# One block of attention and gated FFN on eight cores: order of work at three seams and at the end

### Which function is being tuned?

```python
def reference(x, attention weights, w_gate, w_up, w_down):      # x: [16, 2048, 1024]
    # attention: windowed local heads and pooled latent heads, mixed by a gate
    gate = sigmoid(local @ gl_w + remote_h @ gr_w)
    mixed = gate * local + (1.0 - gate) * remote_h
    x = layernorm(x + (mixed @ out_w + out_b))
    # FFN with ternary weights and activations rounded to 8 bits per token
    wq = round(w * scale).clip(-1, 1) / scale         # scale = 1 / mean(abs(w))
    g = silu(act_quant(x) @ wq_gate.T)
    u = act_quant(x) @ wq_up.T
    h = g * u                                          # 4096 wide
    h = act_quant(h)                                   # scale: 127 / max(abs(h)) of each token
    return layernorm(x + h @ wq_down.T)
```

### Which lines change?

- In the last attention unit VectorE does the four products of chunks 4 to 7 with the four mixings first, and the maxima and the row statistics that belong to these chunks behind them.
- ScalarE issues the first four loads of down weights ahead of the SiLU of chunk 9 of tile 0; before, that was at chunk 11. Each SiLU from chunk 12 on still stands behind the conversion of one chunk of down weights.
- Tile 0's last maxima are split into one of chunks 28 to 30 and one of chunk 31; its transposes stand behind chunk 0 of tile 1 on TensorE and its broadcast behind chunk 1.
- The last tile's second output half is made by token groups: 32 matmuls of one group, then the next group, each with an end of its own, and VectorE finishes a group at each end.

```diff
--- before.py
+++ after.py
@@ -827,12 +827,16 @@
     def t_gate_up(e, i, n):
         for c in range(N_EARLY if i == 0 else 0, 32):
             t_gu(e, i, c, n)
+            if i == 1 and c == 0:
+                t_chain_max(e, 0)
+            if i == 1 and c == 1:
+                t_chain_bc(e, 0)
             if i + 1 < NTILE and c in YT_PE:
                 t_yT(e, i + 1, YT_PE.index(c))
 
     def t_chain_max(e, i):
 
-        e.wait_ge(sm["v_mx"], 8 * i + 8)
+        e.wait_ge(sm["v_mx"], 8 * i + 9)
         bk = bank_s(i)
         for t in range(QG):
             mm = e.transpose(pf(bk, t * 128, (t + 1) * 128), A("mx")[:, t * 128:(t + 1) * 128],
@@ -848,37 +852,54 @@
                           A("dg")[:, t * 128:(t + 1) * 128], start=True, stop=True)
         mm.then_inc(sm["t_bc"], 1)
 
-    def t_down(e, i, n, chain):
+    def t_down(e, i, n):
 
         for p in range(2):
-            if chain:
-                bk = bank_o(i + 1) if p == 0 else bank_s(i + 1)
-            else:
-                bk = bank_o(i) if p == 0 else bank_s(i)
+            bk = bank_o(i + 1) if p == 0 else bank_s(i + 1)
             for kk in range(32):
                 if kk % 16 == 0:
                     seg = t_ring(e, n + 2 * p + kk // 16)
                 if p == 0:
                     e.wait_ge(sm["v_q2"], 32 * i + kk + 1)
                     if kk == 0:
-                        if chain:
-                            if i + 2 < NTILE:
-                                e.wait_ge(sm["a_yt"], QG * (i + 2) + QG)
-                            if i >= 1:
-                                e.wait_ge(sm["v_e1"], QG * i)
-                        else:
-                            e.wait_ge(sm["v_e0"], QG * i)
+                        if i + 2 < NTILE:
+                            e.wait_ge(sm["a_yt"], QG * (i + 2) + QG)
+                        if i >= 1:
+                            e.wait_ge(sm["v_e1"], QG * i)
                 elif kk == 0:
-                    e.wait_ge(sm["v_sxbc" if chain else "v_e1"], (i + 2) if chain else QG * i)
+                    e.wait_ge(sm["v_sxbc"], i + 2)
                 for t in range(QG):
                     mm = e.matmul(pf(bk + t), A("q2")[:, kk * 512 + t * 128:kk * 512 + (t + 1) * 128],
                                   seg[:, (kk % 16) * 512:(kk % 16 + 1) * 512],
                                   start=(kk == 0), stop=(kk == 31))
                 mm.then_inc(sm["t_dn"], 1)
-                if chain and p == 0 and kk == 7:
+                if p == 0 and kk == 7:
                     t_chain_max(e, i + 1)
-                if chain and p == 0 and kk == 27:
+                if p == 0 and kk == 27:
                     t_chain_bc(e, i + 1)
+
+    def t_down_last(e, i, n):
+
+        bk = bank_o(i)
+        e.wait_ge(sm["v_e0"], QG * i)
+        for kk in range(32):
+            if kk % 16 == 0:
+                seg = t_ring(e, n + kk // 16)
+            e.wait_ge(sm["v_q2"], 32 * i + kk + 1)
+            for t in range(QG):
+                mm = e.matmul(pf(bk + t), A("q2")[:, kk * 512 + t * 128:kk * 512 + (t + 1) * 128],
+                              seg[:, (kk % 16) * 512:(kk % 16 + 1) * 512],
+                              start=(kk == 0), stop=(kk == 31))
+            mm.then_inc(sm["t_dn"], 1)
+        bk = bank_s(i)
+        e.wait_ge(sm["v_e1"], QG * i)
+        segs = [t_ring(e, n + 2), t_ring(e, n + 3)]
+        for t in range(QG):
+            for kk in range(32):
+                mm = e.matmul(pf(bk + t), A("q2")[:, kk * 512 + t * 128:kk * 512 + (t + 1) * 128],
+                              segs[kk // 16][:, (kk % 16) * 512:(kk % 16 + 1) * 512],
+                              start=(kk == 0), stop=(kk == 31))
+            mm.then_inc(sm["t_dn"], 1)
 
     def tensor_ffn(e):
         n = 0
@@ -886,12 +907,9 @@
             t_gate_up(e, i, n)
             n += 8
             if i >= 1:
-                t_down(e, i - 1, n, True)
+                t_down(e, i - 1, n)
                 n += 4
-            else:
-                t_chain_max(e, 0)
-                t_chain_bc(e, 0)
-        t_down(e, NTILE - 1, n, False)
+        t_down_last(e, NTILE - 1, n)
 
     def tensor_prog(e):
         tensor_attention(e)
@@ -1157,8 +1175,10 @@
                         v_k(e, v + 1, 1)
                 if j == 4 and v == NU:
                     for i in range(4):
-                        v_gu(e, 0, 4 + i)
+                        v_gu_inner(e, 0, 4 + i)
                         v_mix(e, v - 1, i)
+                    for i in range(4):
+                        v_gu_rest(e, 0, 4 + i)
                 elif j == 4:
                     if old:
                         v_mix(e, v - 1, 0)
@@ -1279,6 +1299,10 @@
                         MAGIC, -MAGIC, ALU.add, ALU.add).then_inc(sm["v_q2"], 1)
 
     def v_gu(e, i, c):
+        v_gu_inner(e, i, c)
+        v_gu_rest(e, i, c)
+
+    def v_gu_inner(e, i, c):
         n = 32 * i + c
         if i >= 1 and c + 1 < 32:
             v_qmul(e, i - 1, c + 1)
@@ -1294,14 +1318,20 @@
         e.tensor_tensor(A("inner")[:, c * 512:(c + 1) * 512],
                         A("sg")[:, (c % 2) * 512:(c % 2 + 1) * 512],
                         pf(bank_s(i) + (2 * c + 1) % 4), ALU.mult).then_inc(sm["v_in"], 1)
+
+    def v_gu_rest(e, i, c):
         if i >= 1 and c + 1 < 32:
             v_qround(e, i - 1, c + 1, None)
         if i >= 2 and c % 7 == 0 and c // 7 < QG:
             v_half1(e, i - 2, c // 7, bank_s(i - 1))
         if i >= 2 and c % 7 == 2 and c // 7 < QG:
             v_norm(e, i - 2, c // 7)
-        if c % 4 == 3:
-            v_amax(e, i, c)
+        if i == 0 and c == 30:
+            v_amax(e, i, c, 28)
+        elif i == 0 and c == 31:
+            v_amax(e, i, c, 31)
+        elif c % 4 == 3:
+            v_amax(e, i, c, c - 3)
         if i < 2:
             v_y_piece(e, i + 1, c)
 
@@ -1312,10 +1342,11 @@
         for c in range(N_EARLY if i == 0 else 0, 32):
             v_gu(e, i, c)
 
-    def v_amax(e, i, c):
-
-        g = c // 4
-        src = A("inner").rearrange("p (c t) -> p t c", c=32)[:, :, c - 3:c + 1]
+    def v_amax(e, i, c, lo):
+
+        g = 8 if i == 0 and c == 31 else c // 4
+        done = 8 * i + (1 if i >= 1 else 0) + g
+        src = A("inner").rearrange("p (c t) -> p t c", c=32)[:, :, lo:c + 1]
         e.wait_ge(sm["v_in"], 32 * i + c + 1)
         if g == 0:
             if i >= 1:
@@ -1323,7 +1354,7 @@
             e.tensor_reduce(A("mx"), src, AX.X, ALU.max,
                             apply_absolute_value=True).then_inc(sm["v_mx"], 1)
         else:
-            e.wait_ge(sm["v_mx"], 8 * i + g)
+            e.wait_ge(sm["v_mx"], done)
             e.tensor_reduce(A("pm"), src, AX.X, ALU.max, apply_absolute_value=True)
             e.drain()
             e.tensor_tensor(A("mx"), A("mx"), A("pm"), ALU.max).then_inc(sm["v_mx"], 1)
@@ -1369,7 +1400,9 @@
     def v_half1(e, i, t, bk):
         o = (i % 2) * 4 + t
         y = A("yb")[:, t * 1024:(t + 1) * 1024]
-        if t == 0:
+        if i == NTILE - 1:
+            e.wait_ge(sm["t_dn"], 64 * i + 32 + t + 1)
+        elif t == 0:
             e.wait_ge(sm["t_dn"], 64 * i + 64)
         e.scalar_tensor_tensor(y[:, 512:1024], pf(bk + t), A("scale2")[:, o:o + 1], y[:, 512:1024],
                                ALU.mult, ALU.add).then_inc(sm["v_e1"], 1)
@@ -1420,9 +1453,7 @@
             v_half0(e, L, t, bank_o(L))
         for t in range(QG):
             v_half1(e, L, t, bank_s(L))
-            if t >= 1:
-                v_norm(e, L, t - 1)
-        v_norm(e, L, QG - 1)
+            v_norm(e, L, t)
 
     def vector_prog(e):
         vector_attention(e)
@@ -1612,12 +1643,12 @@
 
     def a_gu(e, i, c):
         n = 32 * i + c
+        if i == 0 and c == N_EARLY:
+            e.wait_ge(sm["t_o"], 4 * NU)
+            for m in range(4):
+                a_down_load(e, NGU + m)
         for k in down_chunk(i, c):
-            if k == NGU:
-                e.wait_ge(sm["t_o"], 4 * NU)
-                for m in range(4):
-                    a_down_load(e, k + m)
-            else:
+            if k > NGU:
                 a_down_p2(e, k - 1)
         e.wait_ge(sm["t_gu"], 2 * n + 1)
         if n >= 2:
```

### Where does the old version spend its time?

The page is one execution under the profiler, slowest core; times in us unless marked ns, Lnnn a source line. Parts: engine busy times, 40 slices in busy tenths (PEclk is TensorE's granted clock), DMA queues, the critical chain, the costliest instruction groups (busy, mean ns, idle before and its releaser), DMA issues.

```text
span 2340.3 us, 42515 instructions; the slowest of 8 cores (2327.6 to 2340.3 us)
## 1 busy us (share of the span) xinstructions
PE 2135.9 (91%) x13474; PEld 1142.4 (49%) x13474; DVE 1678.6 (72%) x2862; ACT 763.5 (33%) x1474; POOL 457.6 (20%) x576
## 2 busy tenths in 40 slices
PE   4788898998999967898999999999999999999997
PEld 3455565665666633343444444444444444444443
DVE  3688777788887886566975865866857857818764
ACT  1476666566666543143201201201201202201100
POOL 0033323454544453032000000000000000000001
PEclk9899999999999987999999999999999999999998
DMA  9867676354555463477352342342333332322323
GB/s 280 216 200 216 204 212 199 102 145 129 148 152 163 154 201 102 142 252 229 106 180 90 136 144 90 132 157 99 140 121 126 127 110 99 135 73 90 126 73 108
DMA packets 91686, 345.77 MB, mean 148 GB/s; under 512 B 10704, under 2 KB 23376, under 8 KB 77136
## 3 DMA queue, kind: packets, MB, share of 16 engines
q1 hardware_dynamic: 58896, 269.05, 34.9%
q10 hardware_dynamic: 27648, 62.93, 7.5%
q0 software_dynamic: 4928, 11.08, 3.2%
HBM read 291.18 MB, written 62.91 MB: 151 GB/s over the span
## 4 chain that ended last, share of the span: by engine, by line
PE 72%; DVE 9%; DVEq 6%; issue 5%; DMA 4%; ACT 2%; POOL 1%; ACTq 1%; SPq 0%; POOLq 0%
PE ps L822 31%; PE ps L874 19%; PE ps L503 7%; PE ps L678 4%; DMA slab<-tff 2%; PE ps L514 2%; DVE pm L1327 2%; DVEq L1065 1%; DVE d L1063 1%; PE ps L525 1%; DVEq L941 1%; PE ps L653 1%; PE ps L580 1%; PE ps L563 1%; PE ps L598 1%
## 5 line engine op out<-in xcount | busy, mean ns | idle before, releaser
L822 PE MATMUL ps<-xqT,ring 128*128 128x512 bf16 x4096 | 901.6, 381 | 20.4 <-DVE inner L1294 9.8
L822 PEld LDWEIGHTS ps<-xqT,ring 128*128 128x128 fp8e4 x4096 | 400.3, 98 | 506.3 <-issue 39.4
L1625 ACT ACTIVATE sg<-ps,mcols 128x512 f32<-128x512 f32 x256 | 175.9, 687 | 1031.7 <-PE ps L822 958.1
L874 PE MATMUL ps<-ring,q 128*128 128x512 fp8e4 x2048 | 445.4, 379 | 1.6 <-ACT xqT L1584 1.6
L1294 DVE TENSOR_TENSOR inner<-sg,ps 128x512 f32<-128x512 f32 x256 | 175.2, 684 | 199.8 <-PE ps L822 176.0
L874 PEld LDWEIGHTS ps<-ring,q 128*128 128x128 bf16 x2048 | 200.0, 98 | 241.4 <-issue 4.3
L1327 DVE TENSOR_REDUCE pm<-inner 128x512 f32<-128x2048 f32 x56 | 206.4, 3686 | 2.4 <-DVE inner L1294 2.4
L1462 ACT ACTIVATE P<-ps,nmax 128x128 bf16<-128x128 f32 x512 | 146.5, 375 | 188.0 <-DVE nmax L942 187.4
L1265 DVE TENSOR_TENSOR qt<-inner,sxbc 128x512 f32<-128x512 f32 x256 | 175.1, 684 | 4.1 <-DVE q L1278 0.5
L1278 DVE TENSOR_SCALAR q<-qt 128x512 bf16<-128x512 f32 x256 | 107.6, 421 | 89.4 <-PE ps L874 89.3
L1739 POOL TENSOR_TENSOR ors<-omv,cols 128x1 f32<-128x1 f32 x32 | 13.1, 410 | 790.7 <-DVE omv L1385 790.7
(11 more groups left out here) (153 smaller groups left out, 2517.8 us busy)
## 6 DMA issues: line engine op xcount, KB each, us to landing
ring<-tape SPq DMA_DIRECT2D x96, 1024.0 KB, 4.9
slab<-tff SPq DMA_DIRECT2D x160, 512.0 KB, 5.3
res<-xin SPq DMA_DIRECT2D x32, 512.0 KB, 5.4
y1d<-res SPq DMA_DIRECT2D x32, 512.0 KB, 5.9
ys<-y1d SPq DMA_DIRECT2D x32, 512.0 KB, 8.2
y1nd<-ys ACTq DMA_DIRECT2D x32, 512.0 KB, 2.9
dslab<-tff ACTq DMA_DIRECT2D x32, 512.0 KB, 6.2
yb<-y1nd SPq DMA_DIRECT2D x32, 512.0 KB, 7.7
```

Of the source, the lines that this page charges most:

```text
L822: mm = e.matmul(pf(bs + og % 4), seg[:, ((og % 8) * 8 + k) * 128:((og % 8) * 8 + k + 1) * 128], xqT(i)[:, k * 512:(k + 1) * 512], start=(k ...
L874: mm = e.matmul(pf(bk + t), A("q2")[:, kk * 512 + t * 128:kk * 512 + (t + 1) * 128], seg[:, (kk % 16) * 512:(kk % 16 + 1) * 512], start=(k ...
L1625: e.activation(A("sg")[:, (c % 2) * 512:(c % 2 + 1) * 512], pf(bank_s(i) + (2 * c) % 4), AF.Silu, scale=A("mcols")[:, 0:1]).then_inc(sm["a ...
```

### How fast was the old version?

| | before |
|---|---|
| median of 3 | 2344.26 us (lowest 2342.46) |
| profiled execution | 2341.87 us, span 2340.3 us on the slowest core (others from 2327.6 us) |
| TensorE matmul busy | 2135.9 us, 91% of the span |
| VectorE, ScalarE, GpSimd busy | 72%, 33%, 20% |
| chain that ended last | TensorE 72%, VectorE 9% and its queue 6%, DMA 4% |
| mean granted TensorE clock | 0.973 |

### Did it help?

Change in run time: -1.2%.

The change takes the kernel from 2344.25 us to 2315.9 us by the ratio of 0.9879 (95% interval 0.986 to 0.9899): 28.4 us, 24 to 33 by the interval. Executions that were not disturbed read 2342.5 to 2344.3 us before and 2313.5 to 2317.4 us after; the others, which lift the plain median of after to 2335.57 us, are left out of the ratio. The profiled execution of after took 2313.47 us, its cores 2304.6 to 2311.9 us.

What follows compares the result with a forecast made beforehand. TensorE was taken to bound the kernel, through idle time at three seams and the work behind its last matmul. Mixings 7 + loads 4 + chain 8 + end 9 = 28 us, giving 2316 us; predicted 2317 us, range 2308 to 2328.

Steps and rivals of the forecast that it cites:

- The mixings: Last attention unit: with the maxima behind the mixings, TensorE's 4.8 us wait and about 2 us of restart go, together 7.
- the slow restart: Behind the wait for the last mixing: 8 matmuls at 446 ns each instead of 241 ns, about 2 us to save.
- The loads: Tile 0: down weights issued two chunks earlier arrive just in time; 5 us and 2 of restart, 3 come back: 4.
- The 3 us that were to come back on the transfers: Tile 0, DMA queues busy for most of the stage: 3 us of the loads' saving return as waits for later weights.
- The chain: Seam to tile 1: idle 5.55 and 2.60 us and a slow restart go, chunk 2 loses about 2 us; net 8.
- The end: Behind the last matmul: one group of 4.9 us is left where four took 13.7 us; net 9 us.
- The way to slower: Stage 1 starves on DMA: down loads 5 us behind at six or more chunks, ending at 2347 us; over 2% slower 0.01.

### Why was the prediction right in its sum, and where a step missed?

**The measured outcome.** The kernel became 28.4 us faster (ratio 0.9879), against a forecast of 28 us and 2316 to 2317 us. The main cause is idle time of TensorE at three seams, and VectorE's work behind the last matmul, that went away: by the traces of the two kernels the mixings' seam gave 7.5 us, the rest of tile 0 (the loads) 1.9, the chain's seam 8.5 and the end 9.3. Made alone, the parts were worth 7.3 us (mixings), 4.2 us (loads), 8.2 us (chain) and 8.7 us (end), and the product of their four ratios is 0.9880, against 0.9879 for the whole. What was saved early reached the end because TensorE sets the pace of everything behind: from chunk 4 of tile 1 to the last matmul it took 1235.8 us before and 1235.9 us after.

**The mixings, forecast 7 us: right.** TensorE had waited 4.84 us for the last mixing, which stood on VectorE behind a maximum of 3.66 us and row statistics. It now finds it done. VectorE's row for that maximum in the kernel before:

```profile
946.78 3.66 DVE L1327 TENSOR_REDUCE pm<-inner 128x512 f32<-128x2048 f32 x1 [0.17 <-DVE inner L1294]
```

The forecast also counted the slow restart, and it was there: for the ten microseconds behind that wait the granted clock was 0.73; now it is 1.00 through the same work. Two rows of the view by windows, of the kernel before and of the changed one (the clock is the third figure from the end):

```profile
954.00:964.00 10.00, 9.67 (x34) 3.93 (x35) 3.59 (x6) 0.00 (x0) 0.60 (x1) 0.73 0.13 52
```

```profile
940.00:957.00 17.00, 17.00 (x80) 7.71 (x79) 12.09 (x15) 2.16 (x4) 0.33 (x2) 1.00 0.00 1
```

From the first of the output product's matmuls behind the wait to chunk 9 it took 10.0 us on the slowest core before and takes 7.6 us on that of the changed kernel; with the wait of 4.84 us that is 7.3 of the 7.5 us of the seam. The Trainium skill, in TensorE: Matmul & The Clock Gate, section "What's actually happening", says that the array's default is half of its clock (1.2 of 2.4 GHz) and that activity lifts it; the trace agrees, with 446 ns for each of the 8 matmuls behind the wait against 236 ns (1.89 us for 8) without it.

**The loads, forecast 4 us: alone they were worth 4.2 us, but the step's mechanism and its terms missed, and that the size came out is luck.** The step took the 12.8 us from issue to GpSimd as fixed, so that weights issued about 5 us earlier would arrive just in time. But that time isn't fixed. Issued 1.0 to 1.5 us behind the first of two loads of the ring (buffers for weights from the tape, 1 MB a load), the first weights took 8.4 to 12.9 us on the eight cores; with only these loads moved, issued 8 us or more ahead of the ring's, they took 4.3 to 8.0 us. With only the mixings moved, one core had the loads 0.2 us ahead of the ring's and saw 6.9 us, another 0.6 us behind and saw 12.5 us. So the place in front of the ring is worth more than the two chunks. No kernel was made that changes this place alone; that it would do by itself rests on that one core.

The view of the DMA queues of the kernel before, slowest core, shows where the 12.8 us went (q1 is SyncE's queue with the ring, q10 ScalarE's with the down weights, as the bytes of their issues tell; packets, MB, share of 16 engines). From 970 to 975 us, right behind the issue:

```profile
q1 hardware_dynamic: 153, 1.16, 85.9%
q10 hardware_dynamic: 1, 0.00, 0.2%
```

And from 975 to 983 us:

```profile
q1 hardware_dynamic: 211, 1.56, 58.9%
q10 hardware_dynamic: 224, 0.85, 39.6%
```

The down weights' first packet moved 5.0 us after the issue; in the changed kernel it moved 1.0 to 1.9 us after it. Then the two queues moved about as many packets each, but the ring's carry 8 KB and the down weights' 4 KB, so the ring's queue moved 1.56 of 2.41 MB. The Trainium skill, in DMA: Bandwidth & Descriptors, section "Queues, rings and completion order", says that a DMA engine takes the queues it has work for in turn, a packet at a time; the trace agrees from 975 us on, with 211 and 224 packets. What holds the first packet back for 5 us no run shows.

The terms of the sum were each too large. Forecast were a wait of 5 us, 2 us of restart and 3 us that come back. In the mean of the six cores whose traces have every gate-and-up matmul the wait ahead of chunk 14 was 3.1 us (0.4 to 5.0 by core; the forecast took the slowest core's), the matmuls of chunks 12 to 24 became 0.6 us shorter, and 1.9 us came back as waits: net 1.9 us within the whole change. With the loads moved alone only 0.2 us came back, and chunks 9 to 31 became 4.0 us shorter.

**The 3 us that were to come back on the transfers: less, and in part not on the transfers.** After the change the middle of tile 0 (chunks 14 to 24) took 1.4 us longer than before, but kernels whose tile 0 is the same as before differ by as much: the kernel before took 42.2 us there and the one with only its end changed 43.9 us. In the changed kernel the transfers are short there: with the ring's loads cut to an eighth these chunks took 38.7 us instead of 43.6, and TensorE's idle time fell from 6.4 to 2.4 us. Whether they set the pace before the change too no run shows. But 2.0 of the 2.4 us left are the wait ahead of chunk 23, and that comes from GpSimd. Its queue holds a step of a row statistic ahead of the weights; that step waits for VectorE (GpSimd idles 7.05 us in the changed kernel), and then four chunks of weights follow in a row. It was there before the change (1.98 us on six cores) and is 2.69 us now.

**The chain, forecast 8 us: right, 8.45 by the traces.** The idle 5.55 and 2.60 us and the slow restart went, and 1.75 us came back at chunk 2 of tile 1, where 2 were forecast. The reason given, that VectorE reaches tile 1's first product only behind the chain, is right as far as it goes. With tile 0's last maxima in one piece again this wait stayed at 1.74 us though the maxima came later; so it doesn't hang on when the maxima end. At most 0.8 us of it hangs on the place of the broadcast on TensorE, since VectorE has the scales ready that much earlier; the rest is VectorE's work from the broadcast to tile 1's first product. What the split does is to keep TensorE from waiting ahead of the transposes, 2.48 us on the slowest core and 1.3 to 1.7 us on the others.

**The end, forecast 9 us: right.** From the end of the last matmul to the end it took 17.0 us and now takes 7.7. The forecast of 4.9 us for the last group was 0.4 too long (4.5 us from its sum to its normalisation).

**The way to slower, SiLUs that starve for weights at six chunks or more, didn't occur:** three waits of 1.6 to 2.7 us stand in the middle of tile 0 of the slowest core. Only the first, 1.99 us, followed a load of weights; the second, 1.62 us, ended with a product that stood on VectorE behind a maximum of 3.70 us, and the third, 2.69 us, is the one from GpSimd's queue. (Six waits of 5 us are 30 us, so that way would have ended at 2346 us and not at the 2347 stated.)

### What carries over to other kernels?

Where one engine sets the pace and its queue is full behind a seam, its idle time at the seam plus the slow matmuls behind it can be summed from rows. Here it reached the end whole at two seams and at the end of the kernel; where the stage behind was short of transfers, half of it came back. A time from issue to landing is not a property of the transfer: look at what was issued on the other queues just ahead of it and at the size of its packets, and move a small urgent load in front of a large one that can wait. At the end of a program give the last product an order in which its results finish one by one, so that only the last one's work stands behind it.

### What did the runs show that was not expected?

- Two loads of the ring, 1 MB each, issued about a microsecond ahead of a load of 512 KB on another queue, put the start of its consumer off from 4 to 8 us to 8 to 13 us behind the issue. In the one kernel where the two met, 0.2 us ahead made 6.9 us, 0.03 us behind 10.2 and 0.6 us behind 12.5. The late load moved no packet for 3.5 to 5.3 us; then both queues moved equal numbers of packets, of 4 KB against 8 KB.
- Four builds with the first down loads at chunk 11 spread from 92.2 to 94.8 us over chunks 9 to 31, two of them with a tile 0 that doesn't differ at all (92.2 and 94.3). A gain or a loss of 2 us in that stage can't be read from one profile of each kernel, while the mixings' seam and the end repeat to 0.2 us from build to build and the chain's seam to 0.4 us.
- A wait put down to a SiLU on ScalarE came from a small statistic on VectorE, by way of GpSimd's queue: 12.92 us idle there with the transfers thinned out, 7.05 us in the changed kernel and 12.25 us in the kernel before, each time with four chunks of weights done in a row behind it. A statistic placed behind the weights in GpSimd's queue was not tried.
